# Decoder layer: a first norm split over engines, and work moved into the pauses of the drain and of the third attention

## The chip, the cores and the metric

One core of a Trainium2 chip runs the whole program. The metric is the device time of one execution in microseconds (us). Engines: TensorE (PE), VectorE (DVE), ScalarE (ACT), GpSimd (POOL), and SyncE (SP), which only issues transfers here. Each engine works through its own list of instructions in order, and engines wait for each other by semaphores. Lines (L1223) are those of the kernel before.

## What is computed

x is (16, 128, 128): batch b, position s, 128 features. With a plain layer norm ahead of each branch, cut to what matters:

```python
x = x + window_attn(norm(x)) @ w_out             # 16 heads of 8, two windows of 64, causal
x = x + cross_attn(norm(x), ctx, times, buckets) # keys, values by one of 8 weight pairs per row
y0 = norm(x)
a  = y0 + mha(y0) @ ow.T + ob                    # 4 heads of 32, attends over the batch axis
y1 = ln(a) * g1 + be1
g  = softmax(y1 @ wg); e = argmax(g)             # 8 experts, each keeps its first 256 rows
z  = y1 + g[e] * ((y1 @ w1[e] + b1[e]) @ w2[e] + b2[e]) * kept
x  = x + ln(z) * g2 + be2
```

The two expert matrices have no nonlinearity between them, so the kernel multiplies them beforehand (`mexp[e] = w1[e] @ w2[e]`).

## The kernel before

Everything is 128 rows high; a tile is one batch row of (128, 128). The program has five stages.

1. A software pipeline over 32 tiles t: tiles 0 to 15 are the first attention, 16 to 31 the cross attention of the same rows. One pass of `for p in PERIODS` (p = -4 to 38) holds, on every engine, steps of several tiles: on PE `scores_by_key(p)`, `less_max(p)`, `weighted_sum(p-1)`, `turn_o(p-2)`, `turn_heads(p-3)`, `project_out(p-3)`, `scores_by_query(p+2)`. DVE takes maxima of the scores (L475, L478), spreads keys and queries by head, divides, adds residuals, and has `norm_stats` to `norm_rows`, with the power in between on POOL (`norm_power`, L833). ACT does the exps (L946) and copies out of PSUM; `turn_heads` on ACT (L940) writes `ofT`, which `project_out` (L1310) reads.
   Beside it run the sorting of the context rows by bucket: POOL scatters 16 tiles to DRAM (`scatter_ctx`, L841, the last two in period 4), SP loads them back as `srt` in two transfers (L340: tiles 0 to 3; L341: tiles 4 to 22), and in periods 6 to 11 PE turns and multiplies groups of four tiles (`turn_sorted`, L1335; `sorted_kv`). In period 4 DVE makes the padding masks (`pad_masks`, L547, L549), and from period 4 to 19 one pair of `cross_masks` a period.
2. The drain, periods 29 to 38: fewer tiles are left, and between them stand three of the four products of expert pairs (`experts(0)` to `(2)`, L1362, in periods 30, 33, 35, copied to `mexp` by ACT's `expert_copy`), query and key projections of the third attention (`mha_project`, L1381, periods 32, 34, 36), and the turning of y0 (`y0T_turn`, L1371; ACT copies it at L1000).
3. The third attention over four groups i of rows. PE, in order: `mha_by_query(i)` (L1444 mask, L1459 scores, banks 0 to 3), `mha_weighted(i-1)` (sums of exps into bank 5, then weighted values into bank 4), `mha_turn_max(i)` (L1476), `mha_project_v(i+1)` (L1436, into bank 2), `mha_by_key(i)` (banks 4 to 7), `mha_less_max(i)`. DVE: two maxima (L649, L652), `mha_outputs(i-1)` (L659, out of bank 4), `mha_values(i+1)` (L640). ACT: `mha_sums(i-1)`, the copy of the maxima, four exps. Then `first_biases` and `expert_rows` (L1528, L1529) make the experts' bias rows (`crep`, bank 3); ACT spreads them to 16 blocks `cblk` (L1099) at once.
4. The first norm, 16 rows in steps m on PE (`project_and_turn`): projection of row m plus y0 (L1544, L1546) into bank m % 4, the turning of y1 row m-5 (L1553), and the logits of row m-6 (L1559). DVE `first_norm(b)`: `z_rows(b-3)` (L720, scale and bias: y1), `z_stats(b)`, `z_scaled(b-2)` (L713, frees the bank), `pair_variance` on odd b; POOL takes the power of two rows at once (`pair_power`, L895). ACT copies the turned rows (`turned_row`, L1091). `experts(3)` stands at m = 16, then picks (`route_picks` on DVE, `turn_picks`, `spread_hot` on PE), and `place(0)`, `ffn(0)` at m = 20.
5. The ffn rows: DVE `gated(b)` (L780) makes 8 masked copies of a row, PE `ffn(b)` multiplies them (L1615, L1617), DVE adds y1 (L803) and takes the second norm's statistics; ACT and POOL (L900, L902) finish the rows, SP stores pairs of them.

The order inside the first norm before, on DVE:

```python
if b >= 3:
    z_rows(b - 3, 0, ln_rows[:, 1, :], y1, "y1_ready")
if b < B:
    z_stats(b, 0)
if 2 <= b < B + 2:
    z_scaled(b - 2, 0, ln_rows[:, 0, :])
if b < B and b % 2:
    pair_variance(b, 0)
```

## Time and profile before

| | |
|---|---|
| median of 3 runs | 343.6 us (343.5 to 345.75) |
| the profiled execution | 343.04 us, its span 341.2 us |
| PE busy | 314.9 us (92%) |
| DVE busy | 265.1 us (78%) |
| ACT busy | 161.0 us (47%) |
| POOL busy | 118.2 us (35%) |
| granted PE clock, mean | 0.993 |

The span runs from the first to the last recorded instruction. A busy PE is not PE at its peak, since the ends of pipelined matmuls are modelled; so the stages are read by who waits for whom as well as by busy time.

### The profile page before, as it was taken

The page shows a single profiled execution, that of the slowest core. Times are in us where ns is not written, and L with a number is a line of the kernel's source. Part 1 is how long each engine was busy: PE and PEld are TensorE (multiplying, and loading weights), DVE is VectorE, ACT ScalarE, POOL GpSimd, SP SyncE. Part 2 cuts the span into 40 slices and gives each one's busy share as a digit, 9 for nine tenths or more (in the row PEclk, how much of TensorE's full clock was granted, in tenths as well). Part 3 has the DMA queues.
Part 4 walks back from the last instruction along what each step waited for, and adds up shares of the span by engine and source line. Part 5 has one row for each costly group of instructions (what it writes and reads, how often), then busy time and mean ns, then how long its engine had stood idle before and what let it go on. Part 6 is the DMA issues. An engine that isn't in the chain of part 4 may idle for free.

```text
span 341.2 us, 12285 instructions
## 1 busy us (share of the span) xinstructions
PE 314.9 (92%) x4772; PEld 216.5 (63%) x4772; DVE 265.1 (78%) x680; ACT 161.0 (47%) x439; POOL 118.2 (35%) x190
## 2 busy tenths in 40 slices
PE   7789989999999999999999999888789889898993
PEld 3346557677665656646566565655477578797993
DVE  6878898666777999989999998555454449879996
ACT  2236556566665564645646555453144564303330
POOL 1167641000002546462243442336100003204896
PEclk9989999999999999999999999999999999999999
DMA  4963516354562545895910000000000000035312
GB/s 110 311 196 96 174 33 179 96 156 133 168 174 79 132 134 168 186 240 149 238 55 3 2 2 4 5 0 2 2 2 2 4 0 2 3 125 171 110 34 61
DMA packets 36713, 31.89 MB, mean 93 GB/s; under 512 B 4808, under 2 KB 33616, under 8 KB 36528
## 3 DMA queue, kind: packets, MB, share of 16 engines
q1 hardware_dynamic: 34080, 27.37, 28.4%
q0 software_dynamic: 1280, 3.15, 3.4%
q8 instruction: 39, 0.64, 0.8%
q10 hardware_dynamic: 1296, 0.59, 0.7%
q14 instruction: 18, 0.15, 0.1%
HBM read 23.40 MB, written 7.70 MB: 91 GB/s over the span
## 4 chain that ended last, share of the span: by engine, by line
PE 71%; DVE 12%; POOL 7%; issue 4%; DMA 3%; ACT 2%; POOLq 0%; SPq 0%; DVEq 0%; ACTq 0%
PE ps L1223 9%; PE ps L1260 9%; PE ps L1277 9%; PE ps L1233 3%; PE ps L1197 3%; PE ps L1176 3%; PE ps L1310 3%; PE ps L1189 3%; PE ps L1346 3%; DMA room<-ctx_sorted 2%; PE ps L1615 2%; PE ps L1362 2%; POOL rs L895 2%; PE ps L1381 2%; PE ps L1167 2%
## 5 line engine op out<-in xcount | busy, mean ns | idle before, releaser
L946 ACT ACTIVATE pT<-ps 128x512 f32<-128x512 f32 x128 | 73.6, 608 | 80.1 <-PE ps L1233 80.1
L833 POOL TENSOR_TENSOR rstd<-veps,minus_half 128x1 f32<-128x1 f32 x32 | 18.6, 581 | 110.9 <-DVE veps L440 110.8
L475 DVE TENSOR_REDUCE m_pad<-ps 128x8 f32<-128x1024 f32 x32 | 39.1, 1221 | 14.1 <-PE ps L1260 14.0
L451 DVE TENSOR_TENSOR p_sb<-qk_sb,heads 128x512 f32<-128x512 f32 x64 | 43.9, 687 | 0.4 <-issue 0.3
L478 DVE TENSOR_REDUCE m_pad<-ps 128x8 f32<-128x1024 f32 x32 | 38.9, 1215 | 0.0
L1260 PE MATMUL ps<-p_sb,qk_sb 32*128 32x512 f32 x256 | 37.4, 655 | 0.0
L1223 PE MATMUL ps<-p_sb,qk_sb 32*128 32x512 f32 x256 | 37.2, 642 | 0.0
L895 POOL TENSOR_TENSOR rs<-ve,half 128x2 f32<-128x2 f32 x15 | 12.5, 834 | 65.5 <-DVE ve L698 65.4
L1277 PE MATMUL ps<-pT,p_sb 128*32 128x128 f32 x1024 | 34.6, 276 | 0.5 <-issue 0.4
L1615 PE MATMUL ps<-mexp,pT 128*128 128x128 f32 x256 | 31.9, 278 | 1.6 <-DVE room L803 1.6
L1233 PE MATMUL ps<-mT,negsel 32*128 32x128 f32 x512 | 31.6, 356 | 0.0
L1615 PEld LDWEIGHTS ps<-mexp,pT 128*128 128x128 f32 x256 | 29.8, 192 | 2.3 <-DVE pT L780 2.1
L1233 PEld LDWEIGHTS ps<-mT,negsel 32*128 32x128 f32 x512 | 20.6, 186 | 14.2 <-issue 13.9
L1277 PEld LDWEIGHTS ps<-pT,p_sb 128*32 128x32 f32 x1024 | 26.1, 109 | 4.3 <-issue 0.8
L866 POOL TENSOR_TENSOR rs<-ve,half 128x1 f32<-128x1 f32 x16 | 9.2, 578 | 32.3 <-DVE ve L573 32.3
L841 POOL DMA_INDIRECT ctx_sorted<-ctx_sb,slot_i x16 | 18.0, 1122 | 6.0 <-issue 4.0
L848 POOL DMA_INDIRECT kv_sb<-kv_sorted,slot_i x16 | 16.3, 1018 | 3.9 <-issue 3.9
L1310 PE MATMUL ps<-w_out_sb,ofT 128*128 128x128 f32 x64 | 14.6, 310 | 2.1 <-ACT ofT L940 2.1
L497 DVE TENSOR_TENSOR x_sb<-x_sb,ps 128x128 f32<-128x128 f32 x32 | 9.2, 288 | 9.2 <-PE ps L1310 8.5
L1197 PE MATMUL ps<-room,ident_bf 32*32 32x512 bf16 x512 | 14.3, 384 | 1.3 <-issue 0.7
L484 DVE RECIPROCAL rden<-ps 128x16 f32<-128x16 f32 x32 | 8.2, 258 | 9.4 <-PE ps L1176 9.3
L1223 PEld LDWEIGHTS ps<-p_sb,qk_sb 32*128 32x128 f32 x256 | 10.3, 186 | 7.8 <-issue 7.8
(195 smaller groups left out, 654.8 us busy)
## 6 DMA issues: line engine op xcount, KB each, us to landing
room<-mask_rows SPq DMA_DIRECT2D x32, 128.0 KB, 3.7
wkv_sb<-wkv SPq DMA_DIRECT2D x23, 128.0 KB
kv_sorted<-room SPq DMA_DIRECT2D x5, 512.0 KB, 3.2
w1t_sb<-w1t SPq DMA_DIRECT2D x8, 256.0 KB
w_sb<-w SPq DMA_DIRECT2D x8, 256.0 KB
kv_sb<-hot_rows SPq DMA_DIRECT2D x4, 512.0 KB, 4.4
ctx_sorted<-room SPq DMA_DIRECT2D x1, 1472.0 KB, 10.2
tk<-fside SPq DMA_DIRECT2D x1, 1024.0 KB
```

The source lines that it names most:

```text
L451: return dve.tensor_tensor(dst, rows.unsqueeze(1).broadcast_to([128, QUADS, S]), heads[:, 0, :].unsqueeze(2).broadcast_to([128, QUADS, S]) ...
L475: dve.tensor_reduce(m4[:, 0:2, 0:QUADS], ps[:, 0:2, :].rearrange("p g (j k) -> p g j k", j=QUADS), AX.X, ALU.max).then_inc(s["max_low"], 1)
L478: dve.tensor_reduce(m4[:, 2:4, 0:QUADS], ps[:, 2:4, :].rearrange("p g (j k) -> p g j k", j=QUADS), AX.X, ALU.max).then_inc(s["max_high"], 1)
L895: pool.tensor_tensor(rs16[:, 2 * i:2 * i + 2], ve16[:, 2 * i:2 * i + 2], half16[:, 0:2], ALU.pow)\
L946: act.activation(pT[:, t % 2, g, :, :], quad[4 + g], ACT.Exp).then_inc(s["exped"], 1)
L1197: pe.matmul(quad[first + g][32 * c:32 * c + 32], ident_bf[group(g), group(g)], masks[b // 4][group(g), side, c, b % 4, :].unsqueeze(1).bro ...
L1223: pe.matmul(quad[4 + g], keysT(t)[group(g)], qTm[group(g), t % 2, :, :], start=False, stop=False, skip_group_check=True)
L1233: mm = pe.matmul(quad[4 + g][:, j, :], negsel[group(g), j, :], mT[group(g), :], start=False, stop=True, skip_group_check=True)
L1260: pe.matmul(quad[g], qk_sb[group(g), t % 4, 0, :], kTm[group(g), t % 2, :, :], start=False, stop=True, skip_group_check=True)\
L1277: mm = pe.matmul(quad[1][32 * c:32 * c + 32, i, :], vaug[:, t % 4, h, :], pT[:, t % 2, h // 4, h % 4, :], start=(w == 0), stop=(w == 1), s ...
L1310: pe.matmul(bank[5][:, 384:512], ofT[:, :], w_out_sb[:, t // B, :], start=True, stop=True)\
L1615: pe.matmul(dst, prod[:, b % 2, e, :], mexp[:, e, :], start=(e == 0), stop=False, skip_group_check=True)
```

## The change

In the order of the program:

- `pad_masks` moves from DVE to POOL (period 4, behind the last scatters); the mask pairs on DVE start one period later and run to period 20. The load of the sorted rows is split in three (tiles 0 to 3, 4 to 7, 8 to 22); group 1 waits for the second, group 2 for the third.
- In the drain, `experts(0)` moves from period 30 to 31. In periods 31 and 33 the first expert of the pair, and in 32, 34 and 36 the query projection, stand ahead of `project_out`; the second half stays behind it. The wait for the last turned y0 goes behind the first 16 mask matmuls of the third attention.
- In the third attention, `mha_project_v(i)` comes right ahead of `mha_weighted(i-1)`, into bank 4 once the first exp has read it; `mha_by_query` no longer waits for the values, `mha_by_key` does. The weighted sums of i < 3 go to bank 0 (`sums_bank`). `mha_by_key(i)` now waits for Ln of the sums, and `mha_by_query(i)` from i = 2 on for the outputs.
- `expert_rows` is cut in two: four experts ahead of the first norm, four and b2 behind m = 3, into bank 7. ACT makes the 16 blocks one at a time, eight in its first-norm loop, eight behind it.
- y1 is made in three steps: ACT scales the row by its root (`rooted_row`), PE turns it (now at m-6, logits at m-7), ACT adds be1 as a per-partition bias while it copies the turned row, and POOL adds be1's row to the unturned one (`y1_row`), for which the ffn stage then waits. DVE's 16 `z_rows` of the first norm go.
- The picks follow one step earlier on PE (`turn_picks(0)` at m = 16, `ffn(0)` at m = 19, ahead of the last turned rows). The copy of the last expert pair goes from ACT to DVE. `pickT`'s two copies on ACT are taken apart.
- One more small load: be1 as a column.

The core of the diff ("..." marks what is left out):

```diff
-EXPERT_PERIODS = (T - 2, T + 1, T + 3)
+EXPERT_PERIODS = (T - 1, T + 1, T + 3)
...
+        def sums_bank(i):
+            return 0 if i < 3 else 4
...
-            sp.dma_start(srt[:, SORT_GROUP:SORT_TILES, :], rows[:, SORT_GROUP:]).then_inc(s["sorted_rest_in"], 16)
+            sp.dma_start(srt[:, SORT_GROUP:2 * SORT_GROUP, :], rows[:, SORT_GROUP:2 * SORT_GROUP])\
+              .then_inc(s["sorted_more_in"], 16)
+            sp.dma_start(srt[:, 2 * SORT_GROUP:SORT_TILES, :], rows[:, 2 * SORT_GROUP:])\
+              .then_inc(s["sorted_rest_in"], 16)
...
-                if p == 4:
-                    pad_masks()
-                if 0 <= p - 4 < B:
-                    cross_masks(p - 4)
+                if 0 <= p - 5 < B:
+                    cross_masks(p - 5)
...
             for i in range(4):
                 mha_maxima(i)
                 if i >= 1:
+                    mha_values(i)
                     mha_outputs(i - 1)
-                if i < 3:
-                    mha_values(i + 1)
...
             def first_norm(b):
-                if b >= 3:
-                    z_rows(b - 3, 0, ln_rows[:, 1, :], y1, "y1_ready")
                 if b < B:
                     z_stats(b, 0)
...
-            for b in range(B + 3):
+            for b in range(B + 2):
                 first_norm(b)
                 if b == 14:
                     route_picks(0)
-                if b == 17:
-                    gated(0)
+                if b == 15:
+                    dve.wait_ge(s["m_done"], 4)
+                    dve.tensor_copy(mexp[:, 6:8, :], quad[0][:, 0:2, :]).then_inc(s["m_copied"], 1)
+            gated(0)
...
+                if p == 4:
+                    pad_masks()
...
+            def y1_row(b):
+                pool.wait_ge(s["y1T_done"], b + 1)
+                pool.tensor_tensor(y1[:, b, :], y1[:, b, :], ln_rows[:, 1, :], ALU.add).then_inc(s["y1_ready"], 1)
             for i in range(B // 2):
                 pair_power(i, 0)
+                if i >= 3:
+                    y1_row(2 * i - 6)
+                    y1_row(2 * i - 5)
+            for b in range(B - 6, B):
+                y1_row(b)
...
-                act.copy(y1T[:, b, :], bank[4 + (b % 2 if b < 13 else 1)][:, 0:128]).then_inc(s["y1T_copied"], 1)
+                act.activation(y1T[:, b, :], bank[4 + (b % 2 if b < 13 else 1)][:, 0:128], ACT.Identity,
+                               bias=be1_col[:, 0:1]).then_inc(s["y1T_copied"], 1)
+            def rooted_row(b):
+                act.wait_ge(s["rs_ready"], B + b // 2 + 1)
+                act.wait_ge(s["w_ready"], b + 1)
+                act.activation(y1[:, b, :], z16[:, b, :], ACT.Identity, scale=rs16[:, b:b + 1])\
+                   .then_inc(s["y1_rooted"], 1)
...
-            bias_blocks()
-            for b in range(B):
-                turned_row(b)
-                if b == 11:
-                    expert_copy(3)
-                if b == 12:
+            for b in range(B + 2):
+                if b == 2:
+                    bias_rows()
+                    act.wait_ge(s["crep_copied"], 1)
+                if b < B:
+                    rooted_row(b)
+                if b % 2 and b >= 3:
+                    bias_block(b // 2 - 1)
+                if b == 13:
                     turned_picks(0)
+                if b >= 2:
+                    turned_row(b - 2)
+                if b == 14:
+                    turned_picks_exact(0)
                     gate_exps(0)
...
+                if p in EXPERT_PERIODS[:2]:
+                    experts(EXPERT_PERIODS.index(p), 0)
+                if p in QK_PERIODS:
+                    mha_project(QK_PERIODS.index(p), 0)
                 if live(p - 3):
                     project_out(p - 3)
...
             def mha_project_v(i):
+                if i >= 1:
+                    pe.wait_ge(s["f_exped"], 4 * i - 3)
...
             def mha_by_query(i):
-                pe.wait_ge(s["v_ready"], i + 1)
+                if i >= 2:
+                    pe.wait_ge(s["aT_ready"], i - 1)
...
             def mha_by_key(i):
+                pe.wait_ge(s["v_ready"], i + 1)
                 if i >= 1:
-                    pe.wait_ge(s["aT_ready"], i)
+                    pe.wait_ge(s["f_ln_done"], i)
...
                 if i >= 1:
+                    mha_project_v(i)
                     mha_weighted(i - 1)
                 mha_turn_max(i)
-                if i < 3:
-                    mha_project_v(i + 1)
...
-            expert_rows()
+            expert_rows(0)
...
-            for m in range(B + 6):
+            for m in range(B + 7):
                 project_and_turn(m)
+                if m == 3:
+                    expert_rows(1)
                 if m == 16:
                     experts(3)
+                    turn_picks(0)
                 if m == 17:
-                    turn_picks(0)
+                    spread_hot(0)
                 if m == 18:
-                    spread_hot(0)
+                    spread_hot(1)
                 if m == 19:
-                    spread_hot(1)
-                if m == 20:
                     place(0)
                     ffn(0)
```

## Rows read from the trace of the kernel before

**Rows 1.** Windows by stage: stretch, PE, PEld, DVE, ACT, POOL busy; clock; DMA.

```profile
120.00:140.00 20.00, 19.99 (x364) 11.73 (x362) 18.82 (x48) 11.64 (x32) 10.95 (x16) 1.00 0.55 147
219.70:239.60 19.90, 17.01 (x181) 11.27 (x181) 9.41 (x34) 8.13 (x22) 9.91 (x23) 1.00 0.01 2
239.60:271.30 31.70, 27.81 (x608) 20.93 (x608) 15.02 (x16) 11.49 (x23) 0.89 (x3) 1.00 0.01 3
277.80:298.70 20.90, 18.06 (x153) 16.10 (x152) 18.00 (x80) 9.77 (x37) 5.82 (x8) 1.00 0.01 3
298.70:335.50 36.80, 35.17 (x328) 34.24 (x324) 33.32 (x89) 8.77 (x28) 22.94 (x28) 1.00 0.30 103
```

**Rows 2.** Chain that ended last, 49 to 61 us: start, length, what.

```profile
49.01 2.22 DMA ctx_sorted<-ctx_sb,slot_i
51.84 8.40 DMA room<-ctx_sorted
60.28 0.66 PE ps L1335 x4
```

**Rows 3.** Waits of PE, 44 to 62 us: total us, times, longest.

```profile
PE ps L1167 <- DVE m_pad L475: 1.1, 1, 1.1
```

**Rows 4.** Groups by line, POOL to 298 us: busy us, mean ns, idle.

```profile
L889 POOL TENSOR_TENSOR x_sb<-x_sb,ln_rows 128x128 f32<-128x128 f32 x16 | 7.2, 451 | 0.2 <-PE ps L1371 0.2
L854 POOL COPY p_sb<-kv_sb 128x128 f32<-128x128 f32 x16 | 4.6, 289 | 0.0
L1698 POOL MEMSET const-bfloat16-1.0<- 128x1 bf16 x1 | 0.1, 101 | 0.0
```

**Rows 5.** Timeline of DVE and POOL around period 4: start, length, instruction.

```profile
47.36 1.22 DVE L547 TENSOR_SCALAR y<-pad_words 128x2048 bf16<-128x2048 uint8 x1
...
53.36 0.57 POOL L833 TENSOR_TENSOR rstd<-veps,minus_half 128x1 f32<-128x1 f32 x1 [3.40 <-DVE veps L440]
```

**Rows 6.** Waits of PE in the drain, 216 to 240 us.

```profile
PE ps L1310 <- ACT ofT L940: 1.9, 5, 0.6
PE ps L1197 <- ACT room L1000: 0.6, 1, 0.6
```

**Rows 7.** Waits of PE in the third attention, 239.5 to 278 us.

```profile
PE ps L1476 <- DVE m_pad L652: 1.6, 2, 1.1
PE ps L1444 <- DVE room L659: 1.0, 1, 1.0
PE ps L1459 <- DVE ctx_sb L640: 0.9, 1, 0.9
```

**Rows 8.** Timeline of PE and DVE between third attention and first norm.

```profile
275.44 2.05 PE L1528 MATMUL ps<-wkv_sb,pick_expert 128*128 128x128 f32 x16
...
276.03 0.69 DVE L659 TENSOR_TENSOR room<-ps,p_sb 128x512 f32<-128x512 f32 x1 [2.02 <-ACT p_sb L1079]
...
277.83 0.49 PE L1544 MATMUL ps<-ow_sb,room 128*128 128x128 f32 x2
```

**Rows 9.** Timeline of PE, POOL and ACT in first norm and ffn.

```profile
290.64 0.49 PE L1544 MATMUL ps<-ow_sb,room 128*128 128x128 f32 x2
298.67 2.03 PE L1615 MATMUL ps<-mexp,pT 128*128 128x128 f32 x16
...
283.90 0.73 POOL L895 TENSOR_TENSOR rs<-ve,half 128x2 f32<-128x2 f32 x1 [1.28 <-DVE ve L698]
312.73 1.51 POOL L902 TENSOR_TENSOR y<-x_sb,room 128x128 f32<-128x128 f32 x1
...
278.24 4.79 ACT L1099 ACTIVATE p_sb<-wkv_sb,batchof 128x128 f32<-128x128 f32 x16
312.24 0.70 ACT L1121 ACTIVATE room<-room,rs 128x128 f32<-128x128 f32 x2 [0.28 <-POOL rs L895]
```

**Rows 10.** Groups by line, DVE, 277.8 to 298 us.

```profile
L720 DVE SCALAR_TENSOR_TENSOR tk<-room,rs,ln_rows 128x128 f32<-128x128 f32 x16 | 5.6, 350 | 1.3 <-POOL rs L895 0.7
```

**Rows 11.** Waits of PE, 277.8 to 299 us.

```profile
PE ps L1553 <- DVE tk L720: 1.0, 1, 1.0
```

More of the change, by code:

```diff
@@ L862, in add_bo, with pad_masks @@
                 pool.tensor_tensor(rows, rows, bo_rows[:, :], ALU.add).then_inc(s["bo_added"], 1)
+            def pad_masks():
+                pool.wait_ge(s["times_in"], 64)
+                pool.tensor_scalar(negpad, pad_words[:, :, :].bitcast(mybir.dt.uint8), MASKED, -MASKED,
+                                  ALU.mult, ALU.add).then_inc(s["negpad_ready"], 1)
+                pool.tensor_scalar(negpadT[:, :], padT_words[:, :].bitcast(mybir.dt.uint8), MASKED, -MASKED,
+                                  ALU.mult, ALU.add).then_inc(s["negpad_ready"], 1)
             def y0_power(b):
@@ L1122, in by_root @@
                    .then_inc(s["u_ready"], 1)
-            bias_blocks()
-            for b in range(B):
-                turned_row(b)
-                if b == 11:
-                    expert_copy(3)
-                if b == 12:
+            for b in range(B + 2):
[7 more added lines that the diff above has]
+                if b == 13:
                     turned_picks(0)
+                if b >= 2:
+                    turned_row(b - 2)
+                if b == 14:
+                    turned_picks_exact(0)
                     gate_exps(0)
+            for b in range(8, B):
+                bias_block(b)
             turned_picks(1)
+            turned_picks_exact(1)
             gate_exps(1)
@@ L1349, in sorted_kv, with experts @@
                         mm.then_inc(s["kvs_done"], 1)
-            def experts(i):
-                if i == 0:
-                    pe.wait_ge(s["ffn_w_in"], 16 * nloads[0])
-                    pe.wait_ge(s["experts_in"], 32 * E)
-                else:
-                    pe.wait_ge(s["m_copied"], i)
-                pe.wait_ge(s["mT_copied"], T)
-                if i == 3:
-                    pe.wait_ge(s["w_ready"], B - 3)
-                for e in range(2 * i, 2 * i + 2):
+            def experts(i, part=None):
+                if part != 1:
+                    if i == 0:
+                        pe.wait_ge(s["ffn_w_in"], 16 * nloads[0])
+                        pe.wait_ge(s["experts_in"], 32 * E)
+                    else:
+                        pe.wait_ge(s["m_copied"], i)
+                    pe.wait_ge(s["mT_copied"], T)
+                    if i == 3:
+                        pe.wait_ge(s["w_ready"], B - 3)
+                for e in range(2 * i, 2 * i + 2) if part is None else (2 * i + part,):
                     for c in range(FC):
@@ L1363, in experts @@
                                        start=(c == 0), stop=(c == FC - 1))
-                mm.then_inc(s["m_done"], 1)
+                if part != 0:
+                    mm.then_inc(s["m_done"], 1)
             def y0T_turn(b, p):
@@ L1434, in mha_project_v @@
             def mha_project_v(i):
+                if i >= 1:
+                    pe.wait_ge(s["f_exped"], 4 * i - 3)
                 for r in range(QUADS):
-                    mm = pe.matmul(quad[5 if i == 0 else 2][:, r, :], y0T[:, 4 * i + r, :], inw_sb[:, 2 * D:3 * D],
+                    mm = pe.matmul(quad[5 if i == 0 else 4][:, r, :], y0T[:, 4 * i + r, :], inw_sb[:, 2 * D:3 * D],
                                    start=True, stop=True)
@@ L1522, in first_biases, with expert_rows @@
                 mm.then_inc(s["cb_done"], 1)
-            def expert_rows():
-                pe.wait_ge(s["b1w2_ready"], 2)
-                for e in range(E):
-                    pe.matmul(bank[3][:, 0:128], pick_expert[:, :], b1w2[:, e, :], start=(e == 0), stop=False)
-                pe.matmul(bank[3][:, 0:128], pick_expert[0:E, :], b2_sb[:, :], start=False, stop=True)\
-                  .then_inc(s["crep_done"], 1)
+            def expert_rows(part):
+                if part == 0:
+                    pe.wait_ge(s["b1w2_ready"], 2)
+                for e in range(4 * part, 4 * part + 4):
+                    pe.matmul(bank[7][:, 0:128], pick_expert[:, :], b1w2[:, e, :], start=(e == 0), stop=False)
+                if part == 1:
+                    pe.matmul(bank[7][:, 0:128], pick_expert[0:E, :], b2_sb[:, :], start=False, stop=True)\
+                      .then_inc(s["crep_done"], 1)
+            pe.wait_ge(s["aT_ready"], 3)
             first_biases(0)
```

60 lines of the change are left out of this document (32 added, 28 removed).

## The prediction

> **What bounds the kernel now.** I read the windows by stage first [rows 1]. TensorE (PE) is busy nearly all the time (19.99 of 20 us in the steady loop), at a granted clock of 1.00 in all five stretches, so no clock term enters the sum. Where PE is short of its stretch, time can be had: 2.9 us in the drain (19.9 less 17.01), 3.9 us in the third attention (31.7 less 27.81), 2.8 us in the first norm. The last stage (298.7 to 335.5) is different: PE 35.17 and VectorE (DVE) 33.32 of 36.8 us, both nearly full. The change hardly touches it, so it should simply start earlier.
>
> Then I read who waits for whom, stage by stage, and the chain that ended last where a transfer is in it. The chain at 49 to 61 us holds the last scatter, an 8.40 us load of the sorted rows, and then PE [rows 2]. The load ends at 60.24, just before PE wants it. So anything won on PE before that point is swallowed unless the load is split as well.
>
> **Front: the masks leave DVE and the load is split.** In period 4 DVE spends 1.22 us on `pad_masks` [rows 5], and PE then waits 1.1 us for DVE's maxima [rows 3]. Without it that wait goes. PE would come to L1335 1.1 us earlier and wait for the load instead; of that load it needs only 256 KB by then, which the new second load carries. The large remainder, now third in the queue, is needed one period later. Its extra issue on SP stands ahead of a wait for period 6's copies, so it is covered. The 0.3 us that PE already waits there goes too: 1.4 us in all.
>
> The price is on GpSimd (POOL). No POOL instruction over 2,048 columns is in this trace, so I bound it. A one-column memset takes 0.101 us, a one-input copy of 128 columns 0.289, a two-input add 0.451 [rows 4]. Columns then cost 1.5 ns (copy) or 2.7 ns (add): 3.2 us for 2,048 by the copy, 5.7 us by the add; DVE's own 1.22 us is the floor. `pad_masks` has one input, so I take 3.2. It starts when the last scatter has been issued, about 50.0 (issued at 49.01, some 1 us long), and ends near 53.3. Queued behind it is `norm_power` of tile 9, which ran at 53.36 [rows 5] and would now be ready 1.1 us earlier, at 52.3. It is 1.0 us late; DVE's `norm_rows` waits for it, then the first mask pair, then the maxima, then PE. A part is covered by DVE's slack ahead of `norm_rows`; I charge 0.4 us (0 at the floor, 2.9 with the add's price).
>
> The mask pairs also move one period later, so that the last of them falls into period 20, where the y0 statistics begin. DVE is 18.82 of 20 us busy just before [rows 1]; I charge 0.2 us. **Front: 1.4 - 0.4 - 0.2 = 0.8 us** (-1.7 to 1.4).
>
> POOL's adds can stretch beside DVE's work: in the ffn stage one at L902 takes 1.51 us [rows 9], against a mean of 0.451 at L889 in the loop [rows 4]. A rule of the Trainium skill that speaks against this part fits that row: "GPSIMD Engine Reference", sections "1. Specifications" and "3. Performance versus the Vector engine", has GpSimd contend for SBUF with VectorE instructions that read two SBUF inputs, and run ordinary elementwise work about half as fast as VectorE. By twice DVE's 1.22 us the masks would take 2.4 us and the front give 1.2 us, an estimate.
>
> **Drain.** In 216 to 240 us PE waits 1.9 us in five pieces for ScalarE's (ACT) copy of `ofT` ahead of `project_out`, and 0.6 us for the copy of y0T, which stands behind `expert_copy` in ACT's order [rows 6]. The change puts half an expert pair or a query projection (some 0.9 us each) ahead of `project_out` in periods 31 to 34 and 36, and takes the first expert pair out of period 30. No matmul is added. In period 30 PE now comes early to `scores_by_key(31)` and waits about 1 us for DVE's `queries_by_head(31)`, but the expert work it skipped there fills later pauses. Moving the wait for the last y0T copy behind 16 mask matmuls helps a little. I replayed the queue from 217 us: third attention starts about 2.5 us earlier, the sum of the two rows. The bounds: 1.2 us if the new DVE wait is lost whole, 2.9 us, all the idle of the stage. **Drain: 2.5 us.**
>
> **Third attention.** PE's waits are 1.6 us for the upper maxima (two of them, the longer 1.1), 1.0 us for DVE's output product ahead of bank 4, 0.9 us for the first values [rows 7]. By the change the first scores no longer wait for the values (0.9 gone), the sums go to bank 0 so that the key-side scores wait only for Ln and values (1.0 gone), and values(i) are projected while ACT does the exps, ahead of the weighted sum, which covers the second wait for maxima (0.5 gone). What stays is the 1.1 us at the first maxima. What is new is a wait of about 0.5 us behind it, for ACT's copy of the maxima, because the projection that covered it has moved away. New waits for bank 0 (maxima read before the sums are written, output product before the next scores) fall where DVE has been done for over 1 us by the replay. **Third attention: 0.9 + 1.0 + 0.5 - 0.5 = 1.9 us** (1.2 to 2.4).
>
> **Hand-over.** `expert_rows` stands at 275.44 to 277.83 on PE, while the product it hides, the last `mha_outputs`, ends at 276.72 [rows 8]. With half of it (about 1.0 us) moved to m = 3, the first projection starts at about 276.8. **Hand-over: 1.0 us.** The moved half (1.4 us with b2's row) falls where PE waited about 0.4 us for the first banks, so 1.0 us of it is paid again in the next term.
>
> **First norm.** DVE loses 16 instructions of 0.350 us, 5.6 us in all [rows 10]. Two rows now take 0.73 + 1.28 = 2.0 us, in a loop: POOL's power, then DVE's z rows, statistics, variance, power [rows 9]. Afterwards DVE no longer waits for the power. ACT gets two scalings (0.70 us for two of that form at L1121), two turned copies that now carry a bias (priced like them, 0.70), and a bias block (4.79 us for 16, 0.30 each) per pair: 1.7 us. POOL gets the power and two adds, 0.73 + 0.90 = 1.6 us. ACT is the slowest, so a row costs 0.85 us instead of 1.0. From the first projection (277.83) to projection 14 (290.64) are 12.8 us; afterwards 2.5 us for the first four, 1.0 for the moved half, ten rows at 0.85: 12.0, a gain of 0.8.
>
> Behind that, the 1.0 us that PE waits for the last z row at L1553 [rows 11] goes, since `ffn(0)` stands ahead of the last transposes. Picks come sooner too, because `route_picks` no longer waits behind DVE's late rows; against that, three logits of about 0.25 us move behind `ffn(0)`. The 0.4 us copy of the last experts moves from ACT to DVE, where it delays two scalings; I let these cancel but for 0.1. **First norm: 0.8 + 1.0 + 0.1 = 1.9 us** (0 to 3.5). The y1 adds on POOL are done well before the row that reads them, and half the bias blocks come after the loop, eight ffn rows ahead of their use: both at nothing; if the cover were gone, a row would wait 0.45 or 0.30 us.
>
> For the copies with a bias, "ScalarE: Activation LUTs", section "What ACT_TABLE_LOAD costs", of the Trainium skill has each per-partition operand add about 93 ns and back-to-back instructions overlap by as much. By that five instructions a pair take 1.5 us instead of 1.7, and the ten rows give 1 us more, an estimate; L1099's 0.30 us a block agrees with it.
>
> **Sum.** 0.8 + 2.5 + 1.9 + 1.0 + 1.9 = 8.1 us. The profiled execution took 343.04 us (span 341.2 and 1.8 around it): 343.04 - 8.1 = 334.9. The median of the runs is 0.56 above it, so I predict 335.5 us.
>
> **Rivals.**
> A. ACT sets the old cadence. A scaling, the transpose, the turned copy and the logit hand over between ACT and PE twice a row, in ACT's fixed order. At 1.0 us a row the ten rows give nothing and pay the moved half, 1.5 us less than counted: 335.5 + 1.5 = 337.0. Against it: 9.8 us busy of 20.9 on ACT now [rows 1].
> B. The masks on POOL cost the add's price: they end at 55.7, 3.4 us late for tile 9, and 2.9 instead of 0.4 us reach PE: 338.0. For it: adds on POOL do stretch beside DVE (the 1.51 us above); against it: the masks have one input.
> C. The pauses only move. The last stage is nearly full on both engines and ACT stays in order; if drain and attention return half of their 4.4 us as other waits and first norm gives nothing: 335.5 + 2.2 + 1.9 = 339.6, up to 342.
> D. Slower than before: `pad_masks` on POOL alone. Room to tile 9's power is about 2.3 us, and every further microsecond goes through DVE to PE. From the sum without the charge (8.5 us) it decides from about 2.3 + 8.5 = 10.8 us on, 5.2 ns a column, twice the two-input add's; at 15 us the kernel takes about 348. Conversion from bytes is the one thing in its favour.
>
> **Chances.** The forecast 0.60 (its own range 332.5 to 337), A 0.13, B 0.12, C 0.11, D 0.04. A measurement of this kernel tells about 1%, 3.4 us, from no change. Forecast, A and B are all faster by more than that (below 340.2), and half of C: 0.90; the rest of C is the same, 0.06; D is slower, 0.04. The range 332 to 339.5 leaves out D, half of C and a tenth of the forecast.
>
> **What would show it.** Right: no wait of PE for DVE at 50 us and none for the load; POOL's mask under 4 us; PE's waits for `ofT` under 0.5 us in sum; third attention about 1.9 us shorter; powers no more on the critical chain in the first norm, with about 1.7 us a pair; `ffn(0)` near 290.6. Wrong: powers or ACT's copies still 2 us a pair apart, a mask of 5 us or more on POOL, or an ffn stage longer than 36.8 us by what was won ahead of it.

## The result and the profile after

| | before | after |
|---|---|---|
| median of the runs | 343.44 us (10 runs, 341.88 to 345.88) | 333.58 us (10 runs, 331.65 to 337.07) |
| ratio after to before | | 0.9696, 95% interval 0.9662 to 0.973 |
| profiled execution, span | 343.04, 341.2 us | 333.34, 331.5 us |

The ratio is that of the means of the fast runs; of the kernel after, the 337.07 us counts as a slow one. 335.5 us was forecast, with a range of 332.0 to 339.5. To see which terms of the sum made up the time, I cut both traces at the same starts of TensorE (PE) instructions:

| stretch | before | after | change | forecast |
|---|---|---|---|---|
| start to the scores of period 3 | 40.53 | 41.67 | +1.14 | 0 |
| front: to the second group of turned rows | 19.75 | 18.68 | -1.07 | -0.8, period 20 included |
| loop: to `project_out` of period 30 | 156.37 | 155.99 | -0.38 | |
| drain: to `mha_project(3)` | 23.29 | 20.31 | -2.98 | -2.5 |
| third attention: to `first_biases` | 31.38 | 27.50 | -3.88 | -1.9 |
| hand-over: to projection 0 | 6.51 | 5.45 | -1.06 | -1.0 |
| first norm: to projection 14 | 12.81 | 10.89 | -1.92 | -0.8 |
| to `ffn(0)` | 8.03 | 6.90 | -1.13 | -1.1 |
| to `ffn(1)` | 2.67 | 4.32 | +1.65 | 0 |
| to the end of the span | 39.86 | 39.79 | -0.07 | 0 |

The column of changes adds up to 9.70 us, the difference of the spans. The first row is not the change's: it is 40.53 to 41.22 us among the kernels with the old order and 40.32 to 41.67 among those with the new one.

The windows by stage of the kernel after answer to [rows 1], with the same columns: drain, third attention, first norm, last stage.

```profile
219.40:236.30 16.90, 16.41 (x184) 12.27 (x177) 9.21 (x34) 8.29 (x23) 9.58 (x22) 1.00 0.01 2
236.30:264.10 27.80, 26.34 (x608) 19.22 (x608) 14.73 (x16) 11.50 (x24) 1.21 (x4) 1.00 0.01 3
269.60:287.40 17.80, 16.91 (x156) 15.96 (x156) 14.00 (x65) 11.77 (x41) 11.40 (x22) 1.00 0.01 2
287.40:325.80 38.40, 36.15 (x329) 35.06 (x329) 33.97 (x89) 12.39 (x40) 23.82 (x31) 1.00 0.28 99
```

In these windows PE's idle time is now 0.5 us in the drain (16.90 less 16.41; 2.9 before), 1.5 in the third attention (3.9 before) and 0.9 in the first norm (2.8 before). The drain's windows start behind its first waits, though, which are 0.6 us before and 1.1 after. Over the stretches of the table the idle time fell by 1.9 us in the drain, 2.4 in the third attention and 2.0 in the two rows up to `ffn(0)`: 6.3 us, while these stretches lost 9.9 us (2.98 + 3.88 + 1.92 + 1.13). So PE is also busy for less: 27.81 us became 26.34 in the third attention, with the same 608 matmuls. That is the trail to the term that was mis-sized.

PE's waits in the drain and in the third attention answer to [rows 6] and [rows 7]:

```profile
PE ps L1236 <- DVE p_sb L459: 1.1, 1, 1.1
PE ps L1415 <- ACT room L1019: 0.4, 1, 0.4
PE ps L1349 <- ACT ofT L959: 0.2, 1, 0.2
...
PE ps L1528 <- DVE m_pad L652: 1.1, 1, 1.1
PE ps L1534 <- ACT mT L1082: 0.4, 1, 0.4
```

Of the five waits for `ofT` one of 0.2 us is left. The new 1.1 us is `scores_by_key` waiting for the queries by head in period 31, as forecast. In the third attention the first maxima and, behind them, ACT's copy of the maxima are left.

Where the busy time went shows in the sums of one group. First the kernel before, PE and then ScalarE (ACT); `mha_sums` is L1491, the weighted sum L1496, the exps L1070:

```profile
258.20 1.35 PE L1491 MATMUL ps<-pT,ones 128*32 128x512 f32 x7
...
259.39 0.59 PE L1491 MATMUL ps<-pT,ones 128*32 128x512 f32 x1
...
260.90 0.30 PE L1476 MATMUL ps<-ident,m_pad 128*128 128x128 f32 x1
...
256.82 2.06 ACT L1070 ACTIVATE pT<-ps 128x512 f32<-128x512 f32 x4 [2.47 <-PE ps L1482]
```

And after, where L1486 projects the values, L1543 are the sums, L1550 the weighted sum, L1089 the exps:

```profile
245.97 1.16 PE L1486 MATMUL ps<-inw_sb,room 128*128 128x128 f32 x8
247.06 1.07 PE L1543 MATMUL ps<-pT,ones 128*32 128x512 f32 x8
...
248.93 0.33 PE L1528 MATMUL ps<-ident,m_pad 128*128 128x128 f32 x1
...
244.60 2.06 ACT L1089 ACTIVATE pT<-ps 128x512 f32<-128x512 f32 x4 [0.75 <-PE ps L1534]
```

Before, the eighth sum started at 259.39, 1.19 us behind the first, since it needs the last exp, which ended at 258.88 (256.82 + 2.06). Seven sums and seven weighted products count as busy across that time, and PE's list has no wait for it. Sums and weighted sum took 2.70 us (258.20 to 260.90). After, the values stand ahead, the exps end at 246.66, before the first sum starts, and the same 40 matmuls take 1.87 us.

One list does show it, that of PE's weight loads (PEld), in which the load for a sum waits for the exp. Before and then after, over 239.5 to 278 us:

```profile
PEld ps L1491 <- ACT pT L1070: 1.5, 5, 0.4
```

```profile
PEld ps L1543 <- ACT pT L1089: 0.7, 2, 0.4
```

The two that stay are in the last group, whose sums have no values ahead of them: from its first sum to the bias rows are 2.38 us before (273.06 to 275.44) and 2.37 after (265.89 to 268.26). So the trace of the kernel before had the hidden wait on show, in a list that the forecast did not ask for.

The front and the first norm follow with the experiments that explain them.

### The profile page after: what moved, and what is told of

Same layout as the page of the kernel before. It is cut to its first block, busy times and chain, and to the rows that moved or that the text cites. A ratio compares the mean times of both kernels' runs of the same rounds, so it can differ in the third digit from the quotient of the medians.

```text
span 331.5 us, 12320 instructions
## 1 busy us (share of the span) xinstructions
PE 311.3 (94%) x4772; PEld 215.4 (65%) x4772; DVE 261.3 (79%) x663; ACT 166.7 (50%) x454; POOL 126.1 (38%) x208
## 4 chain that ended last, share of the span: by engine, by line
PE 73%; DVE 11%; issue 7%; POOL 5%; ACT 1%; DMA 1%; POOLq 0%; DVEq 0%
PE ps L1299 9%; PE ps L1316 9%; PE ps L1262 8%; PE ps L1236 3%; PE ps L1215 3%; PE ps L1272 3%; PE ps L1349 3%; PE ps L1228 3%; PE ps L1387 3%; PE ps L1672 2%; PE ps L1405 2%; PE ps L1425 2%; PE ps L1332 2%; PE ps L1206 2%; POOL room L909 2%
## 5 line engine op out<-in xcount | busy, mean ns | idle before, releaser
L833 POOL TENSOR_TENSOR rstd<-veps,minus_half 128x1 f32<-128x1 f32 x32 | 18.8, 586 | 109.6 <-DVE veps L448 109.6
L459 DVE TENSOR_TENSOR p_sb<-qk_sb,heads 128x512 f32<-128x512 f32 x64 | 45.0, 705 | 0.4 <-issue 0.3
L1299 PE MATMUL ps<-p_sb,qk_sb 32*128 32x512 f32 x256 | 37.1, 650 | 0.0
L1262 PE MATMUL ps<-p_sb,qk_sb 32*128 32x512 f32 x256 | 36.5, 640 | 0.0
L1672 PE MATMUL ps<-mexp,pT 128*128 128x128 f32 x256 | 31.9, 278 | 1.7 <-DVE pT L777 1.5
L1672 PEld LDWEIGHTS ps<-mexp,pT 128*128 128x128 f32 x256 | 29.8, 192 | 2.5 <-DVE pT L777 2.3
L841 POOL DMA_INDIRECT ctx_sorted<-ctx_sb,slot_i x16 | 16.9, 1054 | 5.4 <-issue 4.0
L1228 PEld LDWEIGHTS ps<-causal,ident_bf 32*32 32x32 bf16 x512 | 4.5, 88 | 17.4 <-issue 10.3
L1228 PE MATMUL ps<-causal,ident_bf 32*32 32x512 bf16 x512 | 14.4, 398 | 1.4 <-DVE p_sb L459 0.9
```

The lines of the kernel that those rows point to most:

```text
L459: return dve.tensor_tensor(dst, rows.unsqueeze(1).broadcast_to([128, QUADS, S]), heads[:, 0, :].unsqueeze(2).broadcast_to([128, QUADS, S]) ...
L833: pool.tensor_tensor(rstd[:, :], veps[:, :], minus_half[:, :], ALU.pow)\
L1228: pe.matmul(quad[first + g][32 * c:32 * c + 32], ident_bf[group(g), group(g)], causal[group(g), side, c, :].unsqueeze(1).broadcast_to([32, ...
L1262: pe.matmul(quad[4 + g], keysT(t)[group(g)], qTm[group(g), t % 2, :, :], start=False, stop=False, skip_group_check=True)
L1299: pe.matmul(quad[g], qk_sb[group(g), t % 4, 0, :], kTm[group(g), t % 2, :, :], start=False, stop=True, skip_group_check=True)\
L1672: pe.matmul(dst, prod[:, b % 2, e, :], mexp[:, e, :], start=(e == 0), stop=False, skip_group_check=True)
```

## The experiments

Each kernel is the one after with the edit shown, if not said otherwise. Stretches are those of the table.

**Third attention: the values behind the sums, or that part alone.** In the first kernel the values still wait for an exp and go to the bank of the scores, but come behind the sums:

```diff
-                    mha_project_v(i)
                     mha_weighted(i - 1)
+                    mha_project_v(i)
```

> The changed kernel, but in the third attention the weighted sums of group i-1 stand ahead of the values of group i, with banks and waits as they are. Theory 1 (the extra gain of this stage is a wait of PE for the last exp inside the sums, which busy time hid and the values ahead now cover): a group takes 7.2 to 7.3 us again instead of 6.55, some 2 us over three groups, kernel 335.3 to 335.8. Rival (it is the bank of the sums, or the scores that no longer wait for the values): groups stay within 0.2 us of 6.55, kernel within 0.5 us of the changed one.

Measured: 336.71 us, ratio 0.9833 (0.9759 to 0.9906); third attention 32.69 us, all the others from the front on within 0.3 us of after. PE's timeline of a group in this kernel:

```profile
258.01 0.44 PE L1494 MATMUL ps<-samepos,ident_bf 32*32 32x512 bf16 x16 [0.68 <-DVE ctx_sb L640]
...
261.35 1.84 PE L1543 MATMUL ps<-pT,ones 128*32 128x512 f32 x8
262.83 1.23 PE L1550 MATMUL ps<-pT,ctx_sb 128*32 128x128 f32 x32
...
265.93 0.44 PE L1494 MATMUL ps<-samepos,ident_bf 32*32 32x512 bf16 x16 [0.67 <-DVE ctx_sb L640]
```

The sums take 1.84 us instead of 1.06 and the weighted sum 1.23 instead of 1.06: the hidden wait is back. The group grew more than expected, to 7.92 us (258.01 to 265.93) from 6.55, because the values, now late, are awaited as well: 0.68 us for VectorE (DVE) in each group, which the expectation did not have. The granted clock was also 0.91 and 0.92 in 236 to 256 us of this execution, so the stage's total says less than its later groups.

The second is the kernel before with the third attention's part alone (values behind the exps in quad[4], `sums_bank`, the moved waits):

```diff
             def mha_project_v(i):
+                if i >= 1:
+                    pe.wait_ge(s["f_exped"], 4 * i - 3)
...
             def mha_by_key(i):
+                pe.wait_ge(s["v_ready"], i + 1)
                 if i >= 1:
-                    pe.wait_ge(s["aT_ready"], i)
+                    pe.wait_ge(s["f_ln_done"], i)
```

> The kernel before with the third attention's part of the change alone: values projected into the bank of the scores once the exps have released it, sums and outputs after them, the outputs' bank alternating. Theory 1 (before, TensorE stood hidden inside the sums for the last exps, and the values ahead of them fill that time): the stretch from the last projection of queries and keys to the first row of the expert biases falls from 31.4 us to about 27.5 us, the groups from 7.26 to about 6.55 us, with the other stretches as before; about 339.6 us, a ratio of 0.989. Rival (the forecast's term: only the waits that the view showed fall away): 29.5 us in that stretch, 341.5 us in all, a ratio of 0.994.

Measured: 340.52 us, ratio 0.9899 (0.9846 to 0.9952). The interval alone does not part the 0.989 from the 0.994. The trace does:

```profile
259.24 1.07 PE L1498 MATMUL ps<-pT,ones 128*32 128x512 f32 x8
260.13 1.06 PE L1505 MATMUL ps<-pT,ctx_sb 128*32 128x128 f32 x32
...
265.79 1.07 PE L1498 MATMUL ps<-pT,ones 128*32 128x512 f32 x8
```

Sums 1.07 and weighted 1.06 us, groups 6.55 us apart (259.24 to 265.79), as after. The stage is 29.08 us in this execution, not 27.5, beside a granted clock of 0.83 in 246 to 256 us. `drain_back` and `one_load` below, which have the whole third attention of the kernel after, took 29.06 us there, also beside a lower clock (last section). From the hand-over on, the stretches are those of before. The larger gain is this part's own.

**Drain: the order of before.** Whole expert pairs and projections behind `project_out`, the first pair in period 30:

```diff
-EXPERT_PERIODS = (T - 1, T + 1, T + 3)
+EXPERT_PERIODS = (T - 2, T + 1, T + 3)
...
-                if p in EXPERT_PERIODS[:2]:
-                    experts(EXPERT_PERIODS.index(p), 0)
-                if p in QK_PERIODS:
-                    mha_project(QK_PERIODS.index(p), 0)
...
```

> The changed kernel with the drain's order of before: experts in periods 30, 33, 35, whole, behind the output projection, as are both projections of queries and keys. Theory (the pauses before the output projection were filled): from the output projection of period 30 to the first projection of the third attention 22.8 to 23.4 us instead of 20.3, with waits for ofT of about 1.9 us. Rival (the pauses would move): under 21.5 us.

Measured: 336.77 us in one run, of which 1.6 us is a longer third attention at a lower clock; PE's waits from 214 to 240 us:

```profile
PE ps L1349 <- ACT ofT L959: 1.9, 5, 0.6
PE ps L1236 <- ACT room L1019: 0.6, 1, 0.6
```

These are [rows 6] again, 1.9 in five pieces and 0.6. From `project_out` of period 30 (215.44) to `mha_project(3)` (238.44) are 23.00 us against 20.31: the filled pauses give 2.7 of the drain's 2.98 us. The other 0.3 is about the 0.35 us that PE stood for the last y0T copy ahead of `mha_project(3)` in the kernel before. This kernel keeps that wait behind the 16 mask matmuls, as the kernel after does, and no time is lost to it there.

**First norm: z rows back on DVE.** DVE scales and adds beta in one instruction again, with POOL's power ahead of it; ACT only copies the turned row:

```diff
+                    dve.scalar_tensor_tensor(y1[:, b - 3, :], z16[:, b - 3, :], rs16[:, b - 3:b - 2],
+                                             ln_rows[:, 1, :], ALU.mult, ALU.add).then_inc(s["y1_rooted"], 1)
...
-                    rooted_row(b)
...
-                    y1_row(2 * i - 6)
-                    y1_row(2 * i - 5)
```

> The changed kernel with y1's rows made on VectorE again, scale and bias in one (16 instructions of 0.35 us), copies without bias, no adds on GpSimd; the order on PE as changed. Theory (the split took VectorE's rows and the power out of one loop): the rows go back to about 1.0 us each instead of 0.78, projection 0 to 14 takes 12.5 to 13.0 us instead of 10.9, kernel 335 to 336.5. Rival (the gain of the first norm is the order of picks and bias rows): projection 0 to 14 stays under 11.5 us.

Measured: 335.38 us, ratio 0.9772 (0.9732 to 0.9812). Powers on POOL and projections on PE:

```profile
274.68 0.73 POOL L909 TENSOR_TENSOR rs<-ve,half 128x2 f32<-128x2 f32 x1 [1.28 <-DVE ve L697]
276.69 0.73 POOL L909 TENSOR_TENSOR rs<-ve,half 128x2 f32<-128x2 f32 x1 [1.28 <-DVE ve L697]
...
274.30 0.49 PE L1596 MATMUL ps<-ow_sb,room 128*128 128x128 f32 x2
...
276.31 0.49 PE L1596 MATMUL ps<-ow_sb,room 128*128 128x128 f32 x2
```

The powers are 2.01 us apart again, each 1.28 us behind DVE's variance, as in [rows 9]. To projection 14 are 13.17 us against 10.89, to `ffn(0)` 7.71 against 6.90, to `ffn(1)` 4.11 against 4.32: the split is worth 2.28 + 0.81 - 0.21 = 2.9 us in these stretches.

**First norm: who sets the row now?** ACT without six of its eight bias blocks in the loop, POOL without its adds there, both done behind it:

```diff
-                if b % 2 and b >= 3:
+                if b in (3, 5):
                     bias_block(b // 2 - 1)
...
-                if i >= 3:
-                    y1_row(2 * i - 6)
-                    y1_row(2 * i - 5)
-            for b in range(B - 6, B):
+            for b in range(B):
                 y1_row(b)
```

> The changed kernel with less in the loop of the first norm: ScalarE makes 2 of the 16 bias blocks in it instead of 8, GpSimd adds be1's row only behind the last power. Theory (PE sets the row, 0.78 us of its own matmuls): rows stay at 0.75 to 0.80 us. Rival (ScalarE at 1.6 us a pair or GpSimd at 1.64 sets it): rows fall to 0.70 us or less.

Measured: 331.50 us in one run; to projection 14 again 10.89 us. Projections in this kernel, and then in the kernel after with its powers on POOL:

```profile
276.37 0.47 PE L1596 MATMUL ps<-ow_sb,room 128*128 128x128 f32 x2
...
277.15 0.47 PE L1596 MATMUL ps<-ow_sb,room 128*128 128x128 f32 x2
```

```profile
276.60 0.47 PE L1599 MATMUL ps<-ow_sb,room 128*128 128x128 f32 x2
...
277.38 0.47 PE L1599 MATMUL ps<-ow_sb,room 128*128 128x128 f32 x2
...
278.31 0.70 POOL L904 TENSOR_TENSOR rs<-ve,half 128x2 f32<-128x2 f32 x1 [0.27 <-DVE ve L697]
...
279.95 0.70 POOL L904 TENSOR_TENSOR rs<-ve,half 128x2 f32<-128x2 f32 x1
```

A row costs 0.78 us in both, so neither ACT nor POOL sets it. PE does: inside those rows neither it nor its weight loads list a wait, and the chain that ended last stays on PE from 275.9 to 281.0 us in the kernel after. The powers are 1.64 us apart, off the chain.

**First norm: the first sum behind the last rows.**

```diff
                 if m == 19:
                     place(0)
-                    ffn(0)
+            ffn(0)
             for b in range(1, B):
```

> The changed kernel with the first batch's sum over the experts behind the last two turned rows and the last three logits again, instead of ahead of them. Theory 5 (ahead, the sum covers ScalarE's turned copies of those rows): the first sum starts 1.7 to 2.0 us later, TensorE waits between the rows for ScalarE, and the second sum starts 0.3 to 0.8 us later; about 334.1 us, a ratio of 0.973. Rival (the rows' 1.65 us only change places with the sum): the first sum later by as much, the second one where it was, 333.6 us.

Measured: 333.75 us, ratio 0.9715 (0.9611 to 0.9819). The tail of the first norm on PE, after and then in this kernel (L1608 turns a row, L1616 is its logits, L1672 the sum over the experts):

```profile
287.39 2.05 PE L1672 MATMUL ps<-mexp,pT 128*128 128x128 f32 x16 [0.15 <-DVE pT L777]
...
290.24 0.33 PE L1608 MATMUL ps<-ident,tk 128*128 128x128 f32 x1 [0.33 <-ACT y1T L1110]
...
291.02 0.39 PE L1616 MATMUL ps<-wg_sb,y1T 128*128 128x8 f32 x2 [0.33 <-ACT y1T L1110]
...
291.71 2.00 PE L1672 MATMUL ps<-mexp,pT 128*128 128x128 f32 x16
```

```profile
286.07 0.33 PE L1608 MATMUL ps<-ident,tk 128*128 128x128 f32 x1 [0.56 <-ACT y1T L1110]
...
287.89 2.03 PE L1672 MATMUL ps<-mexp,pT 128*128 128x128 f32 x16
...
290.43 2.00 PE L1672 MATMUL ps<-mexp,pT 128*128 128x128 f32 x16
```

From projection 0 the first sum starts 2.2 us later (20.03 us against 17.79) and the second 0.46 us later (22.57 against 22.11). The sum ahead covers one of three waits for ACT's turned copies, no more; a difference of that size is not seen in the time. Nor does it give back what the tail lost: from projection 14 to the second sum are 11.22 us after (6.90 + 4.32) and 10.70 before (8.03 + 2.67).

**Tail: the third spread earlier.** `spread_hot(2)` on PE ahead of the last logits instead of behind `ffn(0)`'s rows:

```diff
+                if m == 20:
+                    spread_hot(2)
...
-                if b + 1 < QUADS:
+                if 2 < b + 1 < QUADS:
```

> The changed kernel with the third spread of the picks put between the last two turned rows, ahead of the last logits. Theory (behind the first ffn row 1.8 us go to turned rows and logits in a chain with ScalarE's copies, while VectorE waits 2.1 us for the spread): VectorE's third product starts about 1.5 us earlier, the second ffn row 0.6 to 0.8 us earlier, the span 0.6 to 1.5 us shorter. Rival (the ffn stage is bound later on): the second row comes earlier, the end within 0.3 us of the changed kernel.

Measured: 335.01 us in one run; `ffn(0)` to `ffn(1)` 3.88 us instead of 4.32, less than expected, and the stretch behind it unchanged. The time is above that of after, beside a third attention of 30.58 us at a lower clock (last section).

**Front: one load, or the mask on another engine.** The split load undone:

```diff
-            sp.dma_start(srt[:, SORT_GROUP:2 * SORT_GROUP, :], rows[:, SORT_GROUP:2 * SORT_GROUP])
-            sp.dma_start(srt[:, 2 * SORT_GROUP:SORT_TILES, :], rows[:, 2 * SORT_GROUP:])
+            sp.dma_start(srt[:, SORT_GROUP:SORT_TILES, :], rows[:, SORT_GROUP:])
...
```

> The changed kernel with the sorted rows in two loads again (4 tiles, 19 tiles). Theory (what the front wins ahead of the load is swallowed without the split): PE waits 0.9 to 1.4 us for the load at the second turned group, where it waits for nothing now. Rival (the load comes in time anyway): no wait over 0.3 us there.

Measured: 334.22 us in one run, front 18.68 us as after, no wait for the load: a miss. It was issued at 51.22 and took 7.7 us, so it landed at 58.9, and PE wanted it at 59.20. In [rows 2] it was issued at 51.84 and took 8.40.

The mask on DVE again, the pairs left one period later:

```diff
             def pad_masks():
-                pool.wait_ge(s["times_in"], 64)
-                pool.tensor_scalar(negpad, pad_words[:, :, :].bitcast(mybir.dt.uint8), MASKED, -MASKED,
+                dve.wait_ge(s["times_in"], 64)
+                dve.tensor_scalar(negpad, pad_words[:, :, :].bitcast(mybir.dt.uint8), MASKED, -MASKED,
...
```

> The changed kernel with the padding masks back on VectorE in period 4. Theory (the front's gain is PE's 1.1 us wait for the maxima, less what GpSimd's mask costs): the 1.1 us wait of PE near 50 us returns, the 0.5 us wait in period 5 and the 1.8 us spread of VectorE beside GpSimd's mask go; the stretch from period 3's scores to the second turned group grows by about 0.5 us. Rival (GpSimd's mask costs nothing): it grows by 1.1 us.

Measured: 336.33 us in one run, with 1.6 us more in the drain and 3.1 in the third attention at a lower clock. The front is 18.62 us: a second miss, it is not longer. PE waits 0.4 us for the maxima, not 1.1, with no pair in that period, and the 0.54 us of period 5 is gone. So moving the mask gained nothing net; its cost on POOL ate the gain. The same edit onto ACT:

```diff
+                act.activation(negpad, pad_words[:, :, :].bitcast(mybir.dt.uint8), ACT.Identity,
+                               scale=MASKED, bias=minus_masked[:, 0:1]).then_inc(s["negpad_ready"], 1)
...
```

> The changed kernel with the padding masks on ScalarE, at the end of its period 4, where it stands idle for 2.3 us. Theory (GpSimd's mask holds VectorE's spread up, 1.78 instead of 0.69 us, and PE waits 0.54 us for it): the spread takes 0.69 us, PE's wait of 0.5 us in period 5 goes, the front is 0.5 us shorter. Rival (the spread was late for another reason): the wait stays. If the mask takes over 2.3 us on ScalarE, the exps of period 5 come late instead.

Measured: 331.89 us in one run, front 18.07 us, 0.61 shorter. What the mask did on POOL, and then what ACT's did, with the queries by head on DVE (L459, here L461):

```profile
50.58 1.90 POOL L866 TENSOR_SCALAR y<-pad_words 128x2048 bf16<-128x2048 uint8 x1
...
51.23 1.78 DVE L459 TENSOR_TENSOR p_sb<-qk_sb,heads 128x512 f32<-128x512 f32 x1
...
53.95 0.44 PE L1228 MATMUL ps<-causal,ident_bf 32*32 32x512 bf16 x16 [0.54 <-DVE o_sb L496]
```

```profile
47.63 2.01 ACT L987 ACTIVATE y<-pad_words,minus_masked 128x2048 bf16<-128x2048 uint8 x1
...
50.64 0.68 DVE L461 TENSOR_TENSOR p_sb<-qk_sb,heads 128x512 f32<-128x512 f32 x1
```

The mask took POOL 1.90 us, and DVE's product of two SBUF tiles beside it took 1.78 us instead of 0.69. It ended 0.5 us behind the mask, and PE waited 0.54 us. With the mask on ACT, 2.01 us long and over a microsecond ahead of the product, and nothing on POOL beside it, the product took 0.68, as it did with the mask on DVE.

Last, the kernel before with nothing but the pairs a period later:

```diff
-                if 0 <= p - 4 < B:
-                    cross_masks(p - 4)
+                if 0 <= p - 5 < B:
+                    cross_masks(p - 5)
```

> The kernel before with one edit: VectorE makes the mask pair of a batch one period later; the masks of padded keys stay on VectorE and the rest of the sorted rows stays one load. Theory 4 (the front's gain is the pair taken out of period 4, neither the move to GpSimd nor the split load): from the query-side scores of period 3 to the second group of turned rows 18.6 to 18.8 us instead of 19.75, with TensorE's wait for the maxima at 0.4 us instead of 1.1; about 342.0 us in all. Rival (the forecast's step: VectorE's 1.22 us of masks is the wait, and the load stands behind it): 19.4 us or more in that stretch, since the masks stay and the load lands when it did.

Measured: 344.44 us in one run, front 20.07 us: the rival's side, by the load alone. PE's waits from 38 to 62 us:

```profile
PE ps L1335 <- DMA room<-ctx_sorted: 1.2, 1, 1.2
PE ps L1167 <- DVE m_pad L475: 0.6, 1, 0.6
```

And the load among its DMA issues (the last column is from issue to landing):

```profile
room<-ctx_sorted SPq DMA_DIRECT2D x1, 0.5 KB, 8.7
```

The wait for the maxima fell from 1.1 to 0.6 us, and PE stood ready at 60.11 (61.29 less 1.18), 18.89 us into the front, near the 18.6 to 18.8 of the theory, but then waited 1.2 us for the load, which took 8.7 us from 52.50. The same scatter on POOL, before and after, shows why the load starts late where DVE makes the mask (the mask of before ran at 47.36 for 1.22 us, [rows 5]):

```profile
46.89 1.81 POOL L841 DMA_INDIRECT ctx_sorted<-ctx_sb,slot_i  x1 [0.20 <-issue]
```

```profile
48.03 1.21 POOL L841 DMA_INDIRECT ctx_sorted<-ctx_sb,slot_i  x1 [0.20 <-issue]
```

1.81 against 1.21 us. Counted from the scores of period 3, the rest of the rows is asked for at 11.31 us before (51.84 - 40.53) and 11.28 here, but at 10.70 with the mask on POOL (51.22 - 40.52). That is 0.6 us of the difference; the other 1.0 us is the load's own time, 8.7 against 7.7 us, which no edit here explains (8.4 to 8.7 in the three kernels with one load and the mask on DVE). So the split load covers the late load, and in one execution the mask's move did so alone; had that load taken 8.7 us, it would have landed at 59.9, 0.7 us late. With neither, the deferred pairs are worth nothing.

**Both small gains together:** the mask on ACT and the third spread early, the latter on PE's list as in its own run.

> The changed kernel with two edits of the runs before together: the mask of padded keys made on ScalarE instead of GpSimd, and the third spread of the hot picks put on VectorE's list before the second batch's sum. By the two single looks the front falls by 0.6 us (18.68 to 18.07 us) and the tail by 0.44 us (4.32 to 3.88 us from the first to the second batch's sum): a span of about 330.4 us, a ratio to the kernel before of about 0.967. Rival (the two gains are in stretches that are made up later): 331.5 us of span, as the changed kernel.

Measured: 333.07 us, ratio 0.9703 (0.9661 to 0.9746), against 0.9696 of the kernel after: the same. Its trace has both gains, the front at 18.07 us and 3.88 us from `ffn(0)` to `ffn(1)`, and a span of 330.2; a microsecond is less than these runs vary by.

## Why the prediction was right, and where it was not

**Third attention, 1.9 us forecast, 3.9 measured: the term that was mis-sized.** I took the 27.81 us of busy PE as work and counted the waits that PE lists alone. Those went as forecast: 0.9, 1.0 and 0.5 fell away and about 0.35 came, 2.0 us net; a fourth of 0.4, for the values of the second group (L1444), was not in the sum and went too. That is the 2.4 us of idle time. The other 1.5 us came out of busy time, and its source was the hidden wait, 2.0 us: sums and weighted sum took 2.20, 2.70 and 2.70 us in the three groups before (from 251.05 to 253.25, 258.20 to 260.90, 265.47 to 268.17) and 1.87 us each after, 0.33 + 0.83 + 0.83. Some 0.4 us of it is paid again, since values and turned maxima take 1.35 us of a group instead of 1.23. Putting the values behind the sums brings it back, and this part alone in the kernel before takes it away.

**Drain, 2.5 forecast, 2.98 measured.** Waits and new wait came as the replay had them.

**Hand-over, 1.0 forecast, 1.06 measured.** No run undoes this part alone. The moved half then cost no more in the first norm than I charged: projection 4 starts 3.29 us behind projection 0, where I had 2.5 + 1.0.

**First norm, 1.9 forecast, 1.4 measured (1.92 + 1.13 - 1.65).** Three steps of different worth. The step "ACT is the slowest, so a row costs 0.85 us" fell: a row is 0.78 us whether ACT and POOL are light or not. ACT's five instructions of a pair take 1.49 us (276.60 to 278.09), not 1.7, and PE's pair of rows 1.56. By "ScalarE: Activation LUTs" of the Trainium skill, section "What ACT_TABLE_LOAD costs", with 93 ns for a per-partition operand and as much overlap, the estimate was 1.5 us a pair: the 1.49 agrees, and so do the copies, 0.37 us with a bias and 0.27 without. The 1.13 us up to `ffn(0)` are about the 1.0 us wait of [rows 11]. And the step that let the work behind `ffn(0)` cancel was wrong: two rows and three logits with two waits of 0.33 us stand between the sums, 1.65 us. Up to the second sum that is more than the wait was worth.

**Front, 0.8 forecast with period 20, 1.07 measured: a fair size by wrong steps.** The mask on POOL took 1.90 us, less than the 3.2 I took, and 1.6 times DVE's 1.22. By the Trainium skill's "GPSIMD Engine Reference", section "3. Performance versus the Vector engine", the estimate was 2.4, which is also too long. The mask did not make tile 9's power late. It held up DVE, for 0.54 us at PE, where I charged 0.4. And the split load, which I thought necessary, was not needed in the one execution without it.

**The rivals.** A (old cadence) falls with the 0.78 us, B and D with the 1.90 us. C falls with the drain and the third attention, which kept all they won, the stretch behind `ffn(1)` being 39.79 us against 39.86. The last stage's window is longer, 38.40 us against 36.80, but by the rows that now stand between its first two sums. The five terms gave 10.4 us in place of 8.1 (1.07, 2.98, 3.88, 1.06 and 1.40): the third attention gave 2.0 us more than forecast, the drain 0.5 and the front 0.3 more, the first norm 0.5 less. The median came out 1.9 us below the forecast; that it was no further off is in part luck, since errors offset each other and the profiled execution reached period 3 1.1 us later than before. `ffn(0)` started at 287.39 where I had named 290.6.

## What to carry to other kernels

A busy TensorE is not a working one: where a run of matmuls takes its operands from an engine still at work, compare the same run's length from group to group, and the start of its last matmul with the end of what it needs, and ask for the waits of the weight loads too, since TensorE's own list does not show such a wait. Work that needs nothing of the exps belongs between the scores and the sums. Before moving an elementwise instruction to GpSimd, look at what VectorE does beside it with two SBUF inputs, and try ScalarE.

## What was not expected of the hardware

GpSimd and VectorE hold each other up in both directions. VectorE's 0.69 us product became 1.78 beside GpSimd's mask, and GpSimd's issue of an indirect DMA 1.81 instead of 1.21 beside VectorE's mask. The Trainium skill has a rule in "SBUF — State Buffer", section "Who interferes with whom": the pair of ports that the two share is locked by one of them at a time, and the order of issue decides who blocks; VectorE asks for it in a 2-port mode, or with two SBUF inputs beside a GpSimd instruction that reads SBUF. The first stretch agrees: the product was issued behind the mask and ended 0.53 us behind it (53.01 against 52.48). The forecast had only weighed this against GpSimd. The issue took 1.81 or 1.82 us in the four kernels with the mask on VectorE and 1.20 or 1.21 in the ten without.

TensorE's granted clock fell for a while around the start of the third attention in seven of the profiled executions (in one of them, that of `mask_dve`, in the drain too), and not in the other seven. Here is the kernel with the early third spread, columns as in [rows 1]:

```profile
240.00:243.00 3.00, 1.58 (x53) 1.23 (x38) 2.09 (x2) 0.27 (x1) 0.00 (x0) 1.00 0.02 5
243.00:246.00 3.00, 3.00 (x64) 2.45 (x64) 0.00 (x0) 2.07 (x4) 0.00 (x0) 0.53 0.00 0
246.00:249.00 3.00, 3.00 (x20) 2.10 (x20) 2.46 (x3) 0.00 (x0) 0.00 (x0) 0.50 0.00 0
249.00:252.00 3.00, 3.00 (x69) 1.63 (x65) 0.86 (x2) 1.38 (x3) 0.00 (x0) 0.84 0.02 5
252.00:256.00 4.00, 4.00 (x107) 3.29 (x104) 1.54 (x3) 2.06 (x4) 0.00 (x0) 1.00 0.01 4
```

PE was busy for 1.58 of the 3 us from 240, where it stood 1.1 us for the first maxima and 0.4 for ACT's copy of them; then the clock was at its lower level, 1.2 of 2.4 GHz (0.53 and 0.50), for nearly 7 us, and back at 1.00 from 252. The third attention took 30.58 us here. The kernel after has the same two waits and kept 1.00 there in its profiled execution, with 27.50 us. What decides between the two was not tried. It is one reason why single runs of these kernels differ by more than their edits are worth.
